# Long-convolution kernel: small tables issued beside the second kernel row, Tanh and Sin placed before the decays, all coefficients computed on VectorE, first copy of x on VectorE

### What does this kernel compute?

```python
dt = jnp.exp(log_dt); A = -jnp.exp(log_A_real) + 1j * A_imag; dtA = A * dt[:, None]
Ct = (C[..., 0] + 1j * C[..., 1]) * (jnp.exp(dtA) - 1.0) / A
K = 2.0 * jnp.einsum('hn,hnl->hl', Ct, jnp.exp(dtA[:, :, None] * jnp.arange(L))).real
y = irfft(rfft(u, n=2*L) * rfft(K, n=2*L)[None], n=2*L)[..., :L] + u * D[:, None]
x = x + y * (arange(L) < length)                  # stage 1
h = gelu(einsum('bct,bch->bht', x * cmask, W_sess[sid]) + b_sess[sid])
x = x + (einsum('bht,hs->bst', h, W2) + b2) * tmask   # stage 2
```

### Which lines change?

It leaves the arithmetic as it is and changes order and engines. On SyncE, seven of the nine small table loads are issued after the store of kernel row 1 instead of after the store of kernel row 2; the two loads of `ws` stay. On ScalarE, Tanh and the first Sin come before the decays of the first row, and rounding x's first pair comes after the waves of row 1. GpSimd's four coefficient operations go to VectorE, as does the copy of x's first pair out of PSUM; the four `limit` operations of VectorE come later, and TensorE transposes the fourth pair after the second kernel row instead of before it.

```diff
--- before.py
+++ after.py
@@ -173,7 +173,6 @@
         par_done = sem("par_done")
         mag_arg = sem("mag_arg")
         mag_done = sem("mag_done")
-        half_done = sem("half_done")
         maker = sem("maker")
         wave_arg = sem("wave_arg")
         wave_done = sem("wave_done")
@@ -343,16 +342,17 @@
                 sp.dma_start(to, own).then_inc(w_first[n], 16)
             load_w(0, 1)
             store_kernels(1)
-            load_w(0, 2)
+
             def load_tables():
                 for n, v in enumerate((len2, chans, sid)):
                     sp.dma_start(ints[:, n, :], bass.AP(v.tensor, 0, [[0, P], [1, B]])).then_inc(in_ints, 16)
                 sp.dma_start(sids[:], sid.rearrange("(a b) -> a b", a=1)).then_inc(in_sids, 16)
                 sp.dma_start(bs[:], b_sess).then_inc(in_late, 16)
                 sp.dma_start(w2_s[:], w2).then_inc(in_late, 16)
-                for b in range(2):
-                    sp.dma_start(ws[b * C:(b + 1) * C], w_sess.rearrange("s c n -> c s n")).then_inc(in_ws, 16)
                 sp.dma_start(b2_col[:], bass.AP(b2.tensor, 0, [[0, 2], [1, C], [1, 1]])).then_inc(in_late, 16)
+
+            load_tables()
+            load_w(0, 2)
 
             def body1(i):
                 for k in range(PG):
@@ -363,7 +363,8 @@
                     if k % 2 == 1 and makes(i):
                         store_kernels(i * 2 + (k // 2 + AHEAD))
                     if i == 0 and k == 1:
-                        load_tables()
+                        for b in range(2):
+                            sp.dma_start(ws[b * C:(b + 1) * C], w_sess.rearrange("s c n -> c s n")).then_inc(in_ws, 16)
                     if isinstance(i, int) and i == BODIES - 1 and k == 1:
                         sp.wait_ge(tables_done, 1)
                         for n in range(XRING):
@@ -432,12 +433,6 @@
             pool.wait_ge(par_done, 1)
             pool.wait_ge(chain, 1)
             angles(pool, nc.gpsimd, 0)
-            pool.wait_ge(half_done, 1)
-            nc.gpsimd.tensor_tensor(s[3], s[17], s[12], ALU.mult).then_inc(coef_done, 1)
-            nc.gpsimd.tensor_tensor(s[4], s[10], s[16], ALU.mult).then_inc(coef_done, 1)
-            pool.wait_ge(coef_done, 11)
-            nc.gpsimd.tensor_tensor(stack[:, 2, 0:N], s[3], s[4], ALU.subtract)
-            nc.gpsimd.tensor_tensor(stack[:, 2, N:P], s[4], s[3], ALU.subtract).then_inc(stack_done, 1)
             pool.wait_ge(in_d, 64)
             pool.wait_ge(unit_done, 1)
             nc.gpsimd.tensor_scalar(dplace[:, :, RAD - 1], dplace[:, :, RAD - 1], unit[:], None, ALU.add
@@ -536,21 +531,19 @@
                 act.wait_ge(xf_done, q + 1)
                 nc.scalar.copy(xh[:, q % 2], xf_of(q)).then_inc(xh_done, 1)
 
+            act.wait_ge(stack_done, 2)
+            nc.scalar.activation(small[:, 5, :], stack[:, 1, 0:N], ACT.Tanh, scale=0.5).then_inc(sin_half, 1)
+            act.wait_ge(red_half, 1)
+            nc.scalar.activation(small[:, 6:8, :], small[:, 3:5, :], ACT.Sin, scale=TURN).then_inc(sin_half, 1)
             act.wait_ge(exps_done, 1)
             act.wait_ge(par_done, 1)
             first_decays(0)
-            act.wait_ge(red_half, 1)
-            nc.scalar.activation(small[:, 5, :], stack[:, 1, 0:N], ACT.Tanh, scale=0.5).then_inc(sin_half, 1)
-            nc.scalar.activation(small[:, 6:8, :], small[:, 3:5, :], ACT.Sin, scale=TURN).then_inc(sin_half, 1)
-
-            copy_x(0)
-            split_x(0, 0)
             waves(0)
             first_decays(1)
             decays(slice(GROUP, 2 * GROUP), mag_arg, 1)
             waves(1)
+            split_x(0, 0)
             copy_x(1)
-
 
             def split_w(i, k):
                 need(act, w_loaded[(k // 2) % PG], i * 16 + (16 * (k // GROUP) + 16) - 16 * ((k // 2) % PG == 0))
@@ -692,11 +685,13 @@
             link(STT(s[15], s[6], 2.0, s[7], ALU.mult, ALU.mult))
             STT(s[8], s[13], 1.0, s[14], ALU.add, ALU.mult)
             link(STT(s[16], s[13], 1.0, s[15], ALU.add, ALU.mult))
-            TT(s[12], s[13], s[8], ALU.subtract).then_inc(half_done, 1)
-            dve.wait_ge(half_done, 1)
-            TT(s[5], s[17], s[16], ALU.mult)
+            link(TT(s[12], s[13], s[8], ALU.subtract))
+            for n, one, two in ((3, s[17], s[12]), (4, s[10], s[16]), (5, s[17], s[16])):
+                TT(s[n], one, two, ALU.mult)
             link(TT(s[6], s[10], s[12], ALU.mult))
-            TT(stack[:, 3, 0:N], s[5], s[6], ALU.add)
+            TT(stack[:, 2, 0:N], s[3], s[4], ALU.subtract)
+            TT(stack[:, 2, N:P], s[4], s[3], ALU.subtract)
+            TT(stack[:, 3, 0:N], s[5], s[6], ALU.add).then_inc(stack_done, 1)
             STT(stack[:, 3, N:P], s[5], -1.0, s[6], ALU.mult, ALU.subtract).then_inc(stack_done, 1)
 
             reduce(0)
@@ -751,14 +746,11 @@
             finish_kernels(0)
             angles(dve, nc.vector, 1)
             reduce(1)
-            split_x(0, 0)
-            dve.wait_ge(in_len1, 16)
-            for n in range(2):
-                for g in range(2):
-                    TS(limit[g * B:(g + 1) * B, n:n + 1], len1_i[g * B:(g + 1) * B, :], -float(P * (g != n)), None,
-                       ALU.add).then_inc(limit_done, 1)
+            dve.wait_ge(xt_done, 1)
+            nc.vector.tensor_copy(xf[:, 0], ps_t[:]).then_inc(xf_done, 1)
             dve.wait_ge(mag_done, 2)
             factors(1)
+            split_x(0, 0)
             finish_kernels(1)
 
             def keep_masks():
@@ -805,6 +797,11 @@
                 dve.wait_ge(wh_done, n + 1)
                 TT(blocks(wl, n, False), blocks(wf, n, False), blocks(wh, n, False), ALU.subtract).then_inc(wl_done, 1)
                 if n == 0:
+                    dve.wait_ge(in_len1, 16)
+                    for n in range(2):
+                        for g in range(2):
+                            TS(limit[g * B:(g + 1) * B, n:n + 1], len1_i[g * B:(g + 1) * B, :], -float(P * (g != n)), None,
+                               ALU.add).then_inc(limit_done, 1)
                     keep_masks()
             split_x(0, 1)
             dve.wait_ge(limit_done, 6)
@@ -903,9 +900,11 @@
                 if n == 0:
                     transpose_x(0, 0)
             kernels(0)
-            for k in range(1, HELD):
+            for k in range(1, HELD - 1):
                 transpose_x(0, k)
             kernels(1)
+            pe.wait_ge(xf_done, 1)
+            transpose_x(0, HELD - 1)
             nc.tensor.matmul(ps_k[:, 1, 0:2 * P], ident[:], xf[:, 0, 0, 0:2 * P], start=True, stop=True)
```

### What does the profiler show before the change?

The page is one execution under the profiler, slowest core; times in us unless marked ns, Lnnn a source line. Parts: engine busy times, 40 slices in busy tenths (PEclk is TensorE's granted clock), DMA queues, the critical chain, the costliest instruction groups (busy, mean ns, idle before and its releaser), DMA issues.

```text
span 412.0 us, 6629 instructions
## 1 busy us (share of the span) xinstructions
PE 389.1 (94%) x2178; PEld 257.0 (62%) x2178; DVE 309.2 (75%) x575; ACT 236.2 (57%) x327; POOL 130.8 (32%) x167
## 2 busy tenths in 40 slices
PE   2599989999999999999999999998999999999994
PEld 1568777887887888788788878874333323333331
DVE  6879669977977877977878776552778777777876
ACT  4875564656647547546555553543666666566562
POOL 6401001043012011102100201231567667667665
PEclk9999999999999999999999999999999999999999
DMA  5477989899899898798797897935598989988894
GB/s 113 124 250 247 207 265 300 226 298 290 227 303 299 219 305 268 228 325 249 226 339 212 248 330 213 293 74 153 133 288 266 272 292 265 274 278 276 264 309 169
DMA packets 94288, 102.13 MB, mean 248 GB/s; under 512 B 9142, under 2 KB 78014, under 8 KB 94254
## 3 DMA queue, kind: packets, MB, share of 16 engines
q1 hardware_dynamic: 61694, 85.55, 68.9%
q10 hardware_dynamic: 32560, 16.16, 14.5%
HBM read 67.77 MB, written 33.85 MB: 247 GB/s over the span
## 4 chain that ended last, share of the span: by engine, by line
PE 79%; DMA 6%; DVE 5%; ACTq 3%; ACT 2%; issue 2%; SPq 1%; POOL 0%; DVEq 0%; POOLq 0%
PE ps_y L934 31%; PE ps_y L1011 15%; PE ps_t L1019 14%; PE ps_y L931 7%; PE ps_y L940 6%; PE ps_t L878 5%; DMA wf<-kr 4%; ACTq L236 1%; DVE wl L789 1%; ACTq L498 1%; PE ps_k L885 1%; DMA xc<-xin 1%; DVE z L859 1%; DMA ld<-in_L_cond_log_dt 1%; DVE xin L793 1%
## 5 line engine op out<-in xcount | busy, mean ns | idle before, releaser
L934 PE MATMUL ps_y<-wh,xh 128*128 128x384 f32 (+2 forms) x320 | 109.6, 342 | 2.1 <-DVE wl L789 1.4
L612 ACT ACTIVATE wf<-ps_y,cols 128x512 f32<-128x512 f32 x128 | 77.4, 688 | 54.8 <-PE ps_y L1011 54.7
L934 PE MATMUL ps_y<-wl,xh 128*128 128x384 f32 (+2 forms) x320 | 104.4, 326 | 0.0
L934 PE MATMUL ps_y<-wh,xl 128*128 128x384 f32 (+2 forms) x320 | 104.2, 326 | 0.0
L487 POOL TENSOR_TENSOR z<-z,xc 128x512 f32<-128x512 f32 x63 | 79.9, 1268 | 45.6 <-DVE z L859 45.5
L462 POOL TENSOR_TENSOR wb<-ws,cols 64x128 f32<-64x128 f32 x64 | 32.8, 512 | 154.3 <-DVE xin L793 105.6
L525 ACT COPY xf<-ps_t 128x1024 f32<-128x1024 f32 x29 | 29.5, 1016 | 90.7 <-PE ps_t L878 89.1
L789 DVE TENSOR_TENSOR wl<-wf,wh 128x896 fp32r<-128x896 f32 x62 | 69.0, 1120 | 5.5 <-ACT wh L558 5.1
L859 DVE SCALAR_TENSOR_TENSOR z<-ps_t,b_col,tmask 128x512 f32<-128x512 f32 x64 | 47.7, 747 | 32.2 <-PE ps_t L1019 32.2
L1011 PE MATMUL ps_y<-xc,wb 64*128 64x512 f32 x256 | 63.9, 615 | 2.0 <-DMA xc<-xin 1.0
L747 DVE TENSOR_TENSOR xl<-xf,xh 128x1024 fp32r<-128x1024 f32 x30 | 36.7, 1225 | 36.7 <-ACT xh L534 36.2
(11 more groups left out here) (148 smaller groups left out, 318.4 us busy)
## 6 DMA issues: line engine op xcount, KB each, us to landing
wf<-kr SPq DMA_DIRECT2D x31, 1024.0 KB, 7.6
xcd<-xin SPq DMA_DIRECT2D x126, 128.0 KB, 6.2
out<-z SPq DMA_DIRECT2D x31, 512.0 KB, 5.3
xc<-xcd SPq DMA_DIRECT2D x30, 512.0 KB, 4.4
xin<-in_x ACTq DMA_DIRECT2D x116, 128.0 KB, 5.9
xin<-in_x SPq DMA_DIRECT2D x12, 128.0 KB, 3.1
wf<-kr SPq DMA_DIRECT2D x4, 256.0 KB, 4.3
ws<-in_L_cond_W_sess SPq DMA_DIRECT2D x2, 256.0 KB, 5.6
```

Of the source, the lines that this page charges most:

```text
L612: nc.scalar.activation(hid[:, k % 4, b, :], ps_h[:, k % 2, b, :], ACT.Gelu, bias=cols[:, k // 2, b:b + 1]).then_inc(hid_done, 1)
L934: last = nc.tensor.matmul(dst, v[:, xs, h, cols], lags(w, (2 * k + h) % 4, c, duos), start=(c == 0 and t == 0), stop=False)
```

### How fast was the old version?

| | before |
|---|---|
| time, median of 3 (lowest to highest) | 412.88 us (412.63 to 413.29) |
| the profiled execution: own time / span of its trace | 413.73 us / 412.0 us |
| TensorE (PE) matmul busy | 389.1 us, 94% of the span |
| VectorE (DVE) busy | 309.2 us, 75% |
| ScalarE (ACT) busy | 236.2 us, 57% |
| GpSimd (POOL) busy | 130.8 us, 32% |
| granted TensorE clock, mean | 0.998 of full speed |

### What happened to the run time?

The kernel needs nearly the same time, 0.43% less.

| | before | after |
|---|---|---|
| time, median of 20 executions each (lowest to highest) | 412.62 us (412.01 to 414.22) | 410.97 us (409.08 to 412.30) |
| ratio after to before, 95% interval | | 0.9957 (0.9947 to 0.9967) |
| span of the profiled execution | 412.0 us | 409.2 us |
| TensorE busy | 389.1 us | 388.9 us |
| TensorE idle from 50 to 65 us | 2.24 us | 0.89 us |

The kernel is 0.43% faster, about 1.7 us. The profiled execution of before took 413.73 us, 1.1 us over its median, so the two spans differ by more (2.8 us) than the medians do; small sums of two traces have to be read with that in mind.

What follows compares the result with a forecast made beforehand. The prediction took TensorE to bound the kernel once the convolution runs, so only an earlier start or closed holes could help. It summed 412.9 - 0.5 (start) - 1.9 (hole) = 410.5 us, range 408.6 to 412.6.

Steps and rivals of the forecast that it cites:

- the start: First kernel row, waiting for Sin: coefficients about 1 us earlier, of which 0.5 us was kept as gain.
- nothing later changes but its start: After the start and the hole, later work was expected only to begin earlier, with no further gain or loss.
- the hole: TensorE's 2.24 us idle around pair 4's weights: moving table loads ahead should close most, 1.9 us.
- Sin ahead of the decays: ScalarE's start: with Tanh and Sin before the four decays (1.06 us), the coefficients come about 1 us earlier.
- the coefficients on VectorE: GpSimd's part moved to VectorE, whose operations are shorter: costs about nothing; last one ends at 11.7 us, not 12.72.
- The extra table loads: ScalarE's start: Exp and Sin tables loaded once more, 1.28 us each, though mostly off the path to the first convolution.

### Why the total came out right and its parts did not

**The main cause.** The kernel is faster because of the new order of work in its start: Tanh and Sin ahead of the first decays, the coefficients and the copy of x's first pair on VectorE, and the limits, the rounding of that pair and the fourth pair's transposes later. With this new start alone, and all nine small table loads left where they were, the kernel took 411.08 us, a ratio of 0.9959 (0.9946 to 0.9973) to the kernel before; the whole change has 0.9957 (0.9947 to 0.9967). How the start acts is read from the trace of that run, and is argued and not shown by itself: the first kernel rows are made earlier, and with them all that hangs on the third one (row 2). It is stored at 36.47 us instead of 38.35, the load of the weights made from it, those of pair 4, is issued at 41.58 instead of 43.48, ScalarE gets them at 52.00 instead of 53.86, and TensorE comes to the product of kernel row 5 at 79.90 us instead of 82.01. From there to the end of the first stage that trace takes 199.4 us, with 0.3 us of waiting for x in it, and the one before 198.9, so most of the lead is kept.

**The total was right.** The prediction was 410.5 us with a range of 408.6 to 412.6; measured were 410.97 us, a gain of 1.7 us where 2.4 were forecast. The step that nothing later changes but its start held: TensorE has no wait between about 80 and 270 us, and the stretch from row 5's product to the end of the first stage takes 198.9 us in the traces of both kernels. That the sum came so near is luck as far as its two terms go, for one was too large and the other too small.

**The step that failed: how the gain was shared out.** The prediction gave 0.5 us to the start and 1.9 us to the hole, the idle time of TensorE between 50 and 65 us, that the table loads leave by holding up pair 4's weights. The trace of the kernel after looks like that: the second half of the first pair starts 0.57 us earlier, and the idle time in that stretch falls from 2.24 to 0.89 us. Yet the start alone gave 1.7 us (0.9959), and the table loads alone 412.47 us, a ratio of 0.9993 (0.9977 to 1.0009), which is not apart from no gain, although in that trace the weights' load was issued 3.1 us earlier and TensorE was idle for only 0.43 us there. The fault is to count a hole as a loss by itself. How wide it is depends on when TensorE comes to it: in that trace a lower clock and a slightly later first product made TensorE 1.85 us later, which would have been spent waiting in the hole before, and now was not. And with the new start and the table loads not moved, 1.73 us of the idle time stayed, and the time fell all the same, because both edges of the hole had moved: TensorE waited for the weights from 53.27 to 54.21 us, and before from 54.63 to 56.07.

**The two parts overlap, and are not independent.** With the four coefficient operations on VectorE alone the ratio was 0.9988, and with the table loads moved as well 0.9971: there the loads are worth about 0.7 us (0.9988 - 0.9971, times 412.8; the two intervals just overlap). On top of the whole new start they are worth nothing that these times can show (0.9959 without them and 0.9957 with them), and on top of the old start neither (0.9993; and 0.3 us between two kernels of the old start, with the loads moved and not, in which products that nothing reads stand in TensorE's first waits).

**Sin ahead of the decays was sized too low, and then didn't matter.** The prediction expected about 1 us from Tanh and Sin ahead of the decays, and next to nothing from the coefficients on VectorE. In the trace of the change Sin ends 1.62 us earlier (8.24 us instead of 9.86), because the table load also ran during the wait for Sin's input; with the coefficients on VectorE too, row 0 was written 1.63 us earlier (14.21 instead of 15.84; 14.69 with the coefficients put back on GpSimd), and the first product started 1.49 us earlier. With the decays put back in front, and all else as in the change, row 0 was written only at 15.17 us and row 2 stored at 37.34 instead of 36.38, and the kernel took 410.11 us, a ratio of 0.9942 (0.9929 to 0.9955): no slower. So the times of the first rows do not by themselves set the time of the kernel. The trace of the changed kernel shows where the earlier first product went: at a granted clock of 0.66 of full speed from 20 to 25 us, the fifteen products of the first half took 3.55 us instead of 2.63.

The Trainium skill's "TensorE: Matmul & The Clock Gate", Part 1: The HAM clock gate, says that "the default state is throttled, and activity releases the throttle". The traces agree: in a start in which TensorE mostly waits (busy for 7.4 of the first 20 us in the changed kernel), the same instruction of 128 by 128, put as a filler into a wait, took 0.24 us at 13 us in one kernel, behind a wait for the coefficients (2.93 us for 12), and 0.12 us at 18 us in another, behind transposes of x (1.95 us for 16), the two levels of 1.2 and 2.4 GHz.

But it is not settled that the clock costs the changed kernel time: with TensorE's wait filled by products that nothing reads, the clock stayed at 1.00 in the trace and the ratio was 0.9951 (0.9933 to 0.9968), which is not apart from 0.9957. Nor is it settled that the table loads are worth nothing behind the new start. In the trace of the new start without them, and in that of the change with the filled wait, the clock is 1.00 from 20 to 25 us and the second half of the first pair starts at nearly the same time (25.64 and 25.79 us). Yet row 5's product comes at 79.90 us in the first and at 78.32 in the second: the stretch between is 1.73 us shorter with the table loads moved. In the trace of the change itself the second half starts only at 26.42 us and the stretch ends at 79.80. So a lower clock that takes back what the table loads give is a rival that the runs leave standing; the times, 411.08 and 410.28 us with intervals that overlap, do not decide it. Of the twenty executions of the changed kernel the three under 410 us had a mean granted clock of 0.999 or 1.000, but so had others of up to 412.24 us.

**The extra table loads cost little, as forecast.** Two more are done before 17 us, 1.28 us each. Most of that falls into time in which ScalarE would have waited; what was left over made VectorE wait 0.26 us for the waves of row 0. The Trainium skill's "ScalarE: Activation LUTs", under Table sets: the hidden batching unit, puts Exp and Tanh into one set, so that only Sin needs a load here. The trace agrees: Tanh at 6.36 us follows the Exp of 3.62 us with no load between, and the load stands ahead of Sin.

**What stays open.** Which part of the start carries the gain. Each of the two that were undone, the order of Sin and the coefficients on VectorE, can be missed (0.9942 and 0.9960), and the coefficients alone give 0.9988. Left are the moves around x's first pair: its copy on VectorE, its rounding behind the waves, the late limits, the late transposes. They weren't run by themselves. For them speaks that the changed kernel with the decays in front differs from the kernel with coefficients and table loads alone by just these moves, and that their intervals lie apart (0.9929 to 0.9955 and 0.9960 to 0.9982); against it, that in the one trace of each TensorE comes to row 5's product at 79.02 us. Open with it is whether the clock hides a gain of the table loads, as said above.

### What carries over to other kernels?

An idle stretch of the bounding engine isn't a sum that can be taken back by making its last wait shorter: look at what sets its first edge too, and ask which earlier event moves both. Here the order of work in the first 20 us moved both, and changing it alone gave as much as the whole change, while the wait that the profile showed shrank only from 1.44 to 0.94 us. Where a gain has two parts, run each alone before the sum is believed; a total that comes out right doesn't show that its terms are.

### What did the runs show of the hardware that was not expected?

- A table load of ScalarE did not wait for the input of the activation behind it: it started at 6.63 us, right behind Tanh, while Sin's input was complete only at 7.19 us. Before the change it also came right behind Tanh, which stood behind the decays and ended at 8.24 us: at 8.26.
- A switch of tables took 1.28 us and nothing more: Tanh ended at 6.62 us, the load ran from 6.63, and Sin started at 7.93.
- The granted-clock column stood at 1.00 in the first 20 us of every trace, even where products took twice as long as in another trace (0.24 and 0.12 us for the same instruction). There the durations show the level, not the column.
- In the kernel with the old start and filled waits the clock still fell, to 0.83 of full from 20 to 30 us, and in the same kernel with the table loads moved it did not. Over the executions of the changed kernel the mean granted clock lay between 0.996 and 1.000, so one trace of a start can't tell what the next execution's clock does.
